# The units in which a ring of seven slots is filled: 2, 2, 2 and 1 groups in place of 2, 2 and 3

## The edit

The seven slots of the ring are loaded as four units in place of three: the unit of three slots becomes one of two and one of one. What the code derives from the list follows: there are four semaphores, ten more DMA issues in all, and "all but the last unit" of round 1 is now groups 7 to 12, with group 13 left for step 1 (before: groups 7 to 10, with 11 to 13 left for step 1). Groups 18 and 19 of round 2 are issued in step 10 and group 20 in step 11 (before: 18 to 20 in step 11).

```diff
 XSLOTS = 7
-XUNITS = [(0, 2), (2, 2), (4, 3)]
+XUNITS = [(0, 2), (2, 2), (4, 2), (6, 1)]
 XROUNDS = NG // XSLOTS
```

## The computation

```python
# x: (8, 64, 161, 400) = batch, channel c, frequency f, time t; float32 throughout
u = x.transpose(0, 3, 1, 2).reshape(b * t, c, f)
y = _s4d(u, ...)                # a convolution of length 64 along c, one filter for each f; gelu; Wout over f; GLU
x = y.reshape(b, t, c, f).transpose(0, 2, 3, 1) + x
g = sigmoid(_conv2d(_layernorm(x, w0, b0), Wg, bg, 0))     # norm over c and f, 1x1 convolution over c
x = _conv2d(x, Wi, bi, 0)
return _conv2d(_layernorm(x * g, w1, b1), Wc, bc, 1)       # 3 taps along f
```

## The kernel as it stood

| | before |
|---|---|
| median of 3 runs | 722.83 us (722.48 to 724.43) |
| the profiled execution | 722.09 us |
| its span on the slowest core | 720.0 us (cores: 712.8 to 720.0) |
| TensorE matmuls busy | 617.8 us, 86% |
| VectorE, ScalarE, GpSimd busy | 475.3, 438.1, 430.1 us |
| share of the chain that ended last: PE, DVE, DMA, POOL | 66%, 12%, 8%, 6% |

### Its profile

How to read it: one execution, slowest core, us unless ns; L and a number is a source line. 1 busy time by engine, 2 the same in 40 slices (tenths; PEclk the granted TensorE clock), 3 DMA queues, 4 the chain that set the end, 5 groups by cost and what they waited for, 6 DMA issues and landing times.

```text
span 719.8 us, 13655 instructions; the slowest of 8 cores (712.8 to 720.0 us)
## 1 busy us (share of the span) xinstructions
PE 617.8 (86%) x4744; PEld 591.0 (82%) x4744; DVE 475.3 (66%) x1010; ACT 438.1 (61%) x972; POOL 430.1 (60%) x484
## 2 busy tenths in 40 slices
PE   1067788999969999999969999999879999799698
PEld 1027688899958999999869899999879999789597
DVE  6992256668836567768746567768745577578766
ACT  2024647578846666678746666678746666288543
POOL 9422089936427579846437489746346499556354
PEclk9999989999989999999989999999999999899889
DMA  7719700010037730010047620000067400000023
GB/s 180 210 39 150 188 21 1 1 47 1 1 125 209 207 110 1 13 36 1 1 150 232 184 83 2 24 24 3 1 201 221 147 1 1 2 1 1 1 98 134
DMA packets 36773, 54.92 MB, mean 76 GB/s; under 512 B 15260, under 2 KB 26166, under 8 KB 36250
## 3 DMA queue, kind: packets, MB, share of 16 engines
q1 hardware_dynamic: 36370, 53.55, 26.3%
q0 software_dynamic: 336, 0.51, 0.4%
HBM read 37.11 MB, written 16.93 MB: 75 GB/s over the span
## 4 chain that ended last, share of the span: by engine, by line
PE 66%; DVE 12%; DMA 8%; POOL 6%; issue 3%; SPq 3%; ACT 2%; DVEq 0%; POOLq 0%
PE ps L919 11%; PE ps L845 6%; PE ps L770 5%; PE ps L846 5%; PE ps L847 5%; POOL x L518 5%; PE ps L807 4%; PE ps L812 4%; PE ps L808 4%; PE ps L809 4%; PE ps L830 4%; PE ps L894 4%; DMA x<-in_xt_dram 3%; PE ps L793 3%; PE ps L856 2%
## 5 line engine op out<-in xcount | busy, mean ns | idle before, releaser
L518 POOL TENSOR_TENSOR x<-x,turn 100x322 f32<-100x322 f32 x128 | 159.1, 1265 | 28.1 <-DVE turn L1200 18.5
L498 POOL TENSOR_TENSOR gates<-G,gates 64x256 fp32r<-64x256 f32 x168 | 119.5, 711 | 85.3 <-ACT gates L596 78.5
L544 POOL TENSOR_TENSOR parts<-turn,parts 128x400 fp32r<-128x400 f32 (+1 forms) x84 | 85.6, 1022 | 87.3 <-ACT parts L685 86.2
L1200 DVE TENSOR_TENSOR turn<-ps,turn 100x322 f32<-100x322 f32 x128 | 63.1, 494 | 71.0 <-ACT turn L605 63.9
L845 PE MATMUL ps<-gates,parts 128*100 128x256 f32 x324 | 96.3, 297 | 3.1 <-DVE parts L1218 1.7
L605 ACT ACTIVATE turn<-ps 100x322 f32<-100x322 f32 x128 | 56.2, 440 | 69.6 <-PE ps L812 69.4
L1285 DVE TENSOR_TENSOR turn<-ps,w1c 128x400 f32<-128x400 f32 (+1 forms) x84 | 46.9, 558 | 75.4 <-PE ps L894 74.4
L846 PE MATMUL ps<-gates,parts 128*100 128x256 f32 x324 | 92.0, 284 | 0.0
L847 PE MATMUL ps<-gates,parts 128*100 128x256 f32 x324 | 91.8, 283 | 0.0
L685 ACT ACTIVATE parts<-turn 128x400 fp32r<-128x400 f32 (+1 forms) x84 | 44.1, 526 | 77.3 <-DVE turn L1285 77.1
L770 PE MATMUL ps<-toep,xring 128*100 128x128 f32 x542 | 71.5, 283 | 22.2 <-DMA xring<-in_xc_dram 15.0
(11 more groups left out here) (144 smaller groups left out, 1585.7 us busy)
## 6 DMA issues: line engine op xcount, KB each, us to landing
out_dram<-turn SPq DMA_DIRECT2D x80, 200.0 KB, 2.6
x<-in_xt_dram SPq DMA_DIRECT2D x60, 192.0 KB
xring<-in_xc_dram SPq DMA_DIRECT2D x20, 400.0 KB, 5.0
xring<-in_xc_dram SPq DMA_DIRECT2D x7, 600.0 KB, 5.5
x<-in_xt_dram SPq DMA_DIRECT2D x1, 2200.0 KB
x<-in_xt_dram SPq DMA_DIRECT2D x1, 1825.0 KB
toep<-kdram SPq DMA_DIRECT2D x8, 224.0 KB, 7.9
G<-in_xc_dram SPq DMA_DIRECT2D x1, 1400.0 KB, 13.9
```

Of the source, the lines that this page charges most:

```text
L498: pool.tensor_tensor(gates[r, GL + at:GL + at + n, r], G[r, GP * g:GP * g + n, :], gates[r, GH + at:GH + at + n, r].bitcast(F32), ALU.subt ...
L518: pool.tensor_tensor(dst, dst, glu[s % 2][0:TK].rearrange("p c f -> p f c"), ALU.add).then_inc(residual_added, 1)
L544: pool.tensor_tensor(vl[:, g % VSLOTS, 0:n, :], vw[:, g % 2, 0:n, :], vh[:, g % VSLOTS, 0:n, :].bitcast(F32), ALU.subtract).then_inc(v_low ...
```

## Expected

Bound by a transfer, group 11's late load: 15.3 us of waiting plus up to 3 x 0.99 us of slow matmuls, at most 18.3, less one or two: about 17 us less, 706 us, range 701 to 712.

## Timing with the edit

Run time went down by 2.8%.

The kernel with the change takes 703.08 us (701.32 to 705.28), the kernel before, timed beside it, 723.55 us: a ratio of 0.972, 95% interval 0.969 to 0.975, or 20.5 us less. In the profiled executions core 4 is the slowest core both times, with a span of 720.0 us before and 700.3 us after.

The account below looks back on a forecast made before the run.

Parts of the forecast that it names:

- The main cause: At the start of each last phase TensorE waits for group 11's x; earlier issue removes three waits, 15.3 us.
- Group 13 costs nothing in step 1: In the last phase, group 13 alone still loads in step 1 and is wanted ten steps later; no wait predicted.
- The term that was too small: Slow TensorE matmuls of group 11 after each wait, 2.03 us against 1.04: up to 3 x 0.99 us gained.
- What was taken off: One or two us off the gain, for norms and stores following closer and ten more issues on SyncE.
- The way to the other side: Norms and stores hold last phase anyway, ten added issues of 0.43 us on the path: 727 us; slower, chance 0.02.

## Review

### Why the prediction was right, and where it fell short

The kernel filters the next chunk's x group by group in TensorE, out of a ring of seven slots, and SyncE issues the loads that fill the ring, the loads of tokens and the stores in the order of the code. Each of three last phases begins with the filter of groups 10 and 11 of the next chunk. The change loads the ring in units of 2, 2, 2 and 1 groups in place of 2, 2 and 3, and so moves groups 11 and 12 among the loads that are issued ahead of that phase. It took the kernel from 723.55 to 703.08 us; 706 us (701 to 712) was predicted.

**The main cause: the load of group 11 is no longer issued behind a wait.** The prediction said that at the start of each last phase TensorE stood still for group 11's x, whose load SyncE issued only after the phase's first token load, and that the change issues it in the first norm, tens of microseconds ahead. That holds. Three waits of 6.2, 5.0 and 4.1 us on the slowest core went to none, and the load is issued at 153.6 us in place of 201.1 us. With the units of the change but groups 11 and 12 issued at the old place, the kernel took 719.4 us; with the old units but groups 11 to 13 issued ahead of the first token load, it took 701.3 us; the kernel before took 722.9 us beside both. So it is the place in the queue, and the split only moved the boundary of "all but the last unit".

**Group 13 costs nothing in step 1**, where it is still loaded between the tokens. That was predicted, and so it is: TensorE waits for x on no core after the change.

**The term that was too small: the slow clock behind the wait.** The prediction gave it at most 3 x 0.99 us, by the one group of matmuls that ran at 2.03 us in place of 1.04. But the clock did not come back with that group: after the first wait the granted clock was 0.50 for 3.45 us, the lower of its two levels (1.2 of 2.4 GHz), and 0.62 on average over the next 2.80 us, so the transposes (0.87 in place of 0.51 us for a set) and the first convolution paid too. On the slowest core the three last phases lost 21.8 us, of which 15.3 us are the waits: 6.5 us, or 2.2 us for each wait, where 0.99 was reckoned. A kernel that kept the late load but gave TensorE 3.74 us of needless matmuls inside each wait took 715.6 us beside 722.9 us: from the start of group 11 to the end of the phase, its three last phases were 5.2 to 9.2 us shorter than before on every core. The Trainium skill, in "TensorE: Matmul & The Clock Gate", section "Part 1: The HAM clock gate", says that half rate is the default and that activity lifts it; the trace agrees, with 0.50 behind a wait of 6.2 us and 1.00 throughout the same stretch once the wait was gone.

**What was taken off fits in size only.** One or two us were allowed for norms and stores that follow closer and for the ten added issues. On the slowest core 2.2 us were lost outside the last phases: the first of them began 0.7 us later, and the stretches between them were 1.5 us longer. But in the kernel before, the first last phase began between 196.5 and 202.8 us by core, and a stretch between two of them took 108.6 to 110.8 us; after the change, a stretch takes 108.6 to 110.8 us again. So the 2.2 us cannot be put down to the change, and that they match the allowance is luck. What the stores did cost lies inside the last phases, and the 6.5 us above are what is left after it.

**The way to the other side** was a wait that merely changes its name: norms or stores holding the last phase in place of x. It came true in part, by stores that land late. With the change, the first store of a last phase landed 3.5 to 6.9 us after its issue, where it had taken 1.9 to 2.8 us, and TensorE stood up to 2.2 us for an evacuation that waited for it (before: 1.0 us). That is far less than the waits that went, but it grows with the loads that stand ahead of the store. With group 11 alone issued early, and so 1400 KB of x loaded in step 1 of the last phase in place of 1000 KB, no core waited for x, yet the kernel took 707.0 us: on the slowest core the first stores landed in 6.3 to 6.7 us, TensorE stood for up to 2.7 us and its clock fell to 0.52. With 1000 KB of that spread over later steps it took 701.1 us. So the 4 us by which the change beats the move of group 11 alone go with the bytes that left step 1, for which the prediction had no term. The Trainium skill, in "DMA: Bandwidth & Descriptors", section "Queues, rings and completion order", says that each DMA engine takes the descriptors of a ring in their order; the late stores behind the loads of the same queue, with the DMA engines at 1.00, agree with it.

### What to carry to other kernels

In a queue that issues in order, a load starts when the waits ahead of it are over, not when its own slots are free: look for the load that stands behind a wait it does not need, and move it ahead before changing its size. Price a wait of TensorE by the whole stretch until the granted clock is back at 1.00, not by the wait and the one instruction after it. When a load moves, count the bytes that now stand ahead of the next stores of the same queue.

### What the runs showed that was not expected

A stretch without work much shorter than the waits of before was at times enough to lose the clock, and its length alone does not tell when. With group 11 alone issued early, TensorE waited at about the same place of the first last phase 1.69 us on core 1 and 2.37 us on core 5, each time for an evacuation behind a late store (timeline, then the windows of the 4 us that follow: length, busy us and instructions of TensorE, its weight loads, VectorE, ScalarE and GpSimd, granted clock, share of the DMA engines, GB/s):

```profile
213.84 0.42 PE L919 MATMUL ps<-parts,Wself_h 128*128 128x400 f32 x1 [1.69 <-DVE turn L1298]
213.84:217.84 4.00, 4.00 (x17) 3.77 (x18) 2.38 (x5) 1.78 (x3) 2.08 (x3) 0.63 0.79 231
```

```profile
211.96 0.42 PE L919 MATMUL ps<-parts,Wself_h 128*128 128x400 f32 x1 [2.37 <-DVE turn L1298]
211.96:215.96 4.00, 3.91 (x24) 3.58 (x25) 3.10 (x7) 1.87 (x4) 2.10 (x2) 1.00 0.76 217
```

The shorter gap lost the clock (0.63 on average), the longer one did not (1.00). The change shows the same: 1.9 us on core 3 were followed by 0.57, and 2.2 us on core 0 by 1.00. What decides between the two stays open. So a gap of some 2 us must be priced both ways, and the risk is one more reason to keep the stores of a last phase from landing late.
